# Attention by pairs of heads and 128 queries, with fused mask and maximum and the values' output turned

**Trace summary.** The page is one execution under the profiler, slowest core; times in us unless marked ns, Lnnn a source line. Parts: engine busy times, 40 slices in busy tenths (PEclk is TensorE's granted clock), DMA queues, the critical chain, the costliest instruction groups (busy, mean ns, idle before and its releaser), DMA issues.

```text
span 2320.9 us, 28470 instructions
## 1 busy us (share of the span) xinstructions
PE 2074.5 (89%) x9401; PEld 1499.6 (65%) x9401; DVE 1556.8 (67%) x2378; ACT 1036.6 (45%) x1582; POOL 481.4 (21%) x291
## 2 busy tenths in 40 slices
PE   4999998898388699999999999999869697999998
PEld 3558997676155377777777777777638564555543
DVE  5786666665743598988988898888554476443442
ACT  1002332343012287878787787878324222333331
POOL 0000699872733432332200000000000000000000
PEclk7699999789697899999999999999979897999999
DMA  5003333001021188989898888978303213899997
GB/s 173 0 0 127 128 127 127 1 1 73 0 62 27 28 310 312 342 299 348 313 333 312 334 323 309 345 301 340 144 18 109 83 75 130 340 367 394 379 369 291
DMA packets 97831, 469.61 MB, mean 202 GB/s; under 512 B 25984, under 2 KB 28544, under 8 KB 53472
## 3 DMA queue, kind: packets, MB, share of 16 engines
q1 hardware_dynamic: 78632, 467.07, 53.5%
q0 software_dynamic: 14256, 0.06, 1.5%
q10 hardware_dynamic: 4872, 1.55, 0.3%
HBM read 466.42 MB, written 2.21 MB: 202 GB/s over the span
## 4 chain that ended last, share of the span: by engine, by line
PE 77%; DVE 13%; DMA 4%; issue 3%; ACT 2%; ACTq 1%; DVEq 0%; SPq 0%
PE bank L336 17%; PE bank L338 16%; PE bank L337 16%; PE bank L2041 5%; DMA raw<-in_w_up 3%; PE bank L1716 2%; PE bank L1717 2%; PE bank L1931 2%; PE bank L1756 2%; PE bank L1810 2%; DVE w_lo L331 2%; DVE x_res L1394 2%; PE bank L1855 2%; PE bank L1614 1%; DVE w_lo L470 1%
## 5 line engine op out<-in xcount | busy, mean ns | idle before, releaser
L331 DVE TENSOR_TENSOR w_lo<-raw,w_hi 128x1024 fp32r<-128x1024 f32 x616 | 735.7, 1238 | 260.0 <-ACT w_hi L326 236.3
L326 ACT ACTIVATE w_hi<-raw 128x1024 fp32r<-128x1024 f32 x612 | 633.1, 1057 | 553.6 <-PE bank L338 544.6
L628 POOL DMA_INDIRECT edge_tab<-ew_sum,cell x99 | 189.4, 1913 | 370.6 <-DMA edge_tab<-ew_sum,cell 365.2
L336 PE MATMUL bank<-w_hi,hid_hi 128*120 128x512 f32 x512 | 208.4, 407 | 7.3 <-DVE x_res L1394 6.4
L336 PE MATMUL bank<-w_hi,xe_hi 128*120 128x512 f32 x512 | 208.8, 408 | 1.6 <-DVE xe_lo L1376 1.6
L337 PE MATMUL bank<-w_lo,xe_hi 128*120 128x512 f32 x512 | 202.0, 395 | 0.0
L338 PE MATMUL bank<-w_hi,hid_lo 128*120 128x512 f32 x512 | 201.9, 394 | 0.0
L338 PE MATMUL bank<-w_hi,xe_lo 128*120 128x512 f32 x512 | 201.9, 394 | 0.0
L337 PE MATMUL bank<-w_lo,hid_hi 128*120 128x512 f32 x512 | 201.3, 393 | 0.0
L470 DVE TENSOR_TENSOR w_lo<-raw,w_hi 128x1024 fp32r<-128x1024 f32 (+1 forms) x92 | 99.1, 1098 | 130.1 <-ACT w_hi L465 130.1
L2041 PE MATMUL bank<-raw,act_sb 128*64 128x512 f32 (+1 forms) x704 | 159.7, 606 | 10.8 <-DVE x_res L1394 10.5
(11 more groups left out here) (374 smaller groups left out, 3839.3 us busy)
## 6 DMA issues: line engine op xcount, KB each, us to landing
raw<-in_c_fc SPq DMA_DIRECT2D x128, 1024.0 KB, 5.2
raw<-in_c_proj SPq DMA_DIRECT2D x128, 1024.0 KB, 6.2
raw<-in_w_down SPq DMA_DIRECT2D x80, 1024.0 KB, 9.3
raw<-in_w_up SPq DMA_DIRECT2D x40, 1024.0 KB, 11.7
raw<-in_w SPq DMA_DIRECT2D x10, 1024.0 KB, 5.0
raw<-in_wq SPq DMA_DIRECT2D x4, 1024.0 KB, 7.9
raw<-in_wk SPq DMA_DIRECT2D x4, 1024.0 KB, 4.8
wf<-in_wf SPq DMA_DIRECT2D x1, 4096.0 KB, 14.8
```

The costliest lines, as they stand in the source:

```text
L326: act.activation(w_hi[u % SPL][:], raw[n % RAW][:, u % 2, :], ACT.Copy).then_inc(hi_done, 1)
L331: dve.tensor_tensor(w_lo[u % SPL][:, 0:w], raw[(u // 2) % RAW][:, u % 2, 0:w], w_hi[u % SPL][:, 0:w].bitcast(F32), ALU.subtract).then_inc( ...
L336: pe.matmul(o, lh, rh, start=start, stop=False)
L628: pool.indirect_dma_start(edge_tab, bass.IndirectOffsetOnAxis(ap=cell[:, t:t + 1].bitcast(U32), axis=0), ew_sum[:, t:t + 1], None, bounds_ ...
```

**Old kernel.**

- time, median of three runs: 2309.51 us (2305.7 to 2318.77)
- profiled execution: its own time, span: 2322.64 us, 2320.9 us
- granted TensorE clock, mean: 0.927 of full speed
- busy: TensorE, VectorE, ScalarE, GpSimd: 2074.5, 1556.8, 1036.6, 481.4 us
- first score to first product of the output projection: 402.46 to 527.26 us

**Task.**

```python
# N = 384, H = 16 heads, D = 64
q2 = (q @ wiq.T + biq).reshape(N, H, D).transpose(1, 0, 2)
k2 = (k @ wik.T + bik).reshape(N, H, D).transpose(1, 0, 2)
v2 = (v @ wiv.T + biv).reshape(N, H, D).transpose(1, 0, 2)
scores = jnp.einsum('hnd,hmd->hnm', q2, k2) * scale + mask[None]
attn = jax.nn.softmax(scores, axis=-1)
out = jnp.einsum('hnm,hmd->hnd', attn, v2)
out = out.transpose(1, 0, 2).reshape(N, OUT_F)
return out @ wo.T + bo
...
# the next layer quantises its input and its 1024 x 1024 weight in blocks of 32
wq, ws = _mx_quantize(w2)
wd = (wq * ws[..., None]).reshape(w2.shape)
out = xd @ wd.T + bias
```

**Modification.** A pair of heads is now worked on for 128 queries at a time, so that the attention has 24 such pieces. The two heads' scores use rows 0 to 63 and 64 to 127 of TensorE's array, the two heads' products with the values its columns 0 to 63 and 64 to 127; the values are now the stationary operand and the output comes out turned, so that the turns of the output before its projection are left out. One VectorE instruction adds mask and scores, scales by -1/8 and takes the minimum (the mask is stored times 8); the exponential is taken with scale -1. The division by the sum is made on the shares ahead of the turn. The output of a pair is split in high and low part when it is there. VectorE now makes three steps of the quantisation behind each weight unit instead of one or two, and one behind each piece of attention instead of two behind each head; the wait of the fifth step stays. The tile row_sel and one constant's set-up move to a later place of GpSimd's program.

```diff
@@ -45,6 +46,10 @@
+WHOLE = ()
+SHARED = [c for c in range(QCHUNKS) if c not in WHOLE]
+PAIRS = HEADS // 2
+CHUNKS = PAIRS * NT
...
@@ -344,6 +350,15 @@
+    def turned_by_dve(k):
+        return k % 4 == 3
+
+    def turned_wait(eng, k):
+
+        eng.wait_ge(sem("at_act"), k + 1 - (k + 1) // 4)
+        if k >= 3:
+            eng.wait_ge(sem("at_dve"), (k + 1) // 4)
...
@@ -217,9 +224,8 @@
     q2T = place("q2T", F0, [P, KT, N], F32)
     k2T = place("k2T", PA[0], [P, KT, N], F32)
     v2 = place("v2", PA[2], [P, NT, D], F32)
-    att_s = [place(f"att_s{i}", PB[0] + 4608 * i, [P, NT, N], F32) for i in range(2)]
-    att_t = [place(f"att_t{i}", PB[2] + 4608 * i, [P, NT, N], F32) for i in range(2)]
-    att_o = place("att_o", PA[1], [P, NT, D], F32)
+    att_s = [place(f"att_s{i}", PA[1] + 3072 * i, [P, 2, N], F32) for i in range(3)]
+    att_t = [[place(f"att_t{i}{h}", PB[2 - i] + 4608 * h, [P, NT, N], F32) for h in range(2)] for i in range(2)]
 
     wf = place("wf", WF, [P, KT, D], F32)
     xdT = place("xdT", PA[1], [P, KT, N], F32)

@@ -392,8 +407,10 @@
 
     def weight_chunk(c):
 
-        return (wf[:, c // 2, (c % 2) * HALF:(c % 2 + 1) * HALF], wf_scale[:, c * 16:(c + 1) * 16],
-                wq_t[c % 2], wq_t[2])
+        part = (wf[:, c // 2, (c % 2) * HALF:(c % 2 + 1) * HALF], wf_scale[:, c * 16:(c + 1) * 16])
+        if c in WHOLE:
+            return part + tuple(wq_own)
+        return part + (wq_t[SHARED.index(c) % 2], wq_t[2])
 
     class Moe:
 

@@ -611,10 +625,10 @@
             ins.then_inc(sem("pool_link"), 1)
             pool.wait_ge(sem("pool_link"), links[0])
 
-        for c in range(QCHUNKS):
-            pool.wait_ge(sem("wq_front"), c + 1)
-            for i in range(QFRONT, QSTEPS):
-                quant_step(pool, link, i, *weight_chunk(c), fused=False)
+        for i, c in enumerate(SHARED):
+            pool.wait_ge(sem("wq_front"), i + 1)
+            for step in range(QFRONT, QSTEPS):
+                quant_step(pool, link, step, *weight_chunk(c), fused=False)
             pool.engine_nop().then_inc(sem("wq_done"), 1)
         pool.wait_ge(sem("xq_front"), 1)
         for i in range(QFRONT, QSTEPS):

@@ -711,19 +728,36 @@
         t_stage("wik", k2T, bias_cols["bik"])
         hi_upto(unit_of("wiv") + 12)
 
-        for h in range(HEADS):
-            act.wait_ge(sem("s_ready"), h + 1)
-            for nt in range(NT):
-                act.activation(att_s[h % 2][:, nt, :], att_s[h % 2][:, nt, :], ACT.Exp, bias=nmax[h % 2][:, nt:nt + 1],
-                               accum_out=esum[h % 2][:, nt:nt + 1]).then_inc(sem("exp_done"), 1)
-            for mt in range(2):
-                act.wait_ge(sem("at_pe"), 3 * h + mt + 1)
-                if h >= 2:
-                    act.wait_ge(sem("av_pe"), h - 1)
-                act.activation(att_t[h % 2][:, mt, :], bank[3 * (h % 2) + mt][:, 0:N], ACT.Copy) \
+        def turned_out(c):
+
+            p, nt = c // NT, c % NT
+            for hd in range(2):
+                k = 2 * c + hd
+                if turned_by_dve(k):
+                    continue
+                act.wait_ge(sem("at_pe"), k + 1)
+                if p >= 2:
+                    act.wait_ge(pe_bank, PE_BANK.after("to", p - 1))
+                act.activation(att_t[p % 2][hd][:, :, nt * P:(nt + 1) * P],
+                               bank[4 + k % 3][:, 0:N].rearrange("p (m n) -> p m n", m=NT), ACT.Copy) \
                     .then_inc(sem("at_act"), 1)
 
-        transposed_in("to", pair_hi[0])
+        def pair_high(p):
+            act.wait_ge(pe_bank, PE_BANK.after("to", p + 1))
+            act.activation(pair_hi[0][:, p, :], bank[7][:, 0:N], ACT.Copy).then_inc(act_evac, 1)
+
+        for c in range(CHUNKS):
+            b = c % 3
+            for hd in range(2):
+                act.wait_ge(sem("s_ready"), 2 * c + hd + 1)
+                act.activation(att_s[b][:, hd, :], att_s[b][:, hd, :], ACT.Exp, bias=nmax[b][:, hd:hd + 1], scale=-1.0,
+                               accum_out=esum[b][:, hd:hd + 1]).then_inc(sem("exp_done"), 1)
+            if c:
+                turned_out(c - 1)
+            if c >= 5 and c % NT == 2:
+                pair_high((c - 5) // NT)
+        turned_out(CHUNKS - 1)
+        pair_high(PAIRS - 1)
         hi_upto(unit_of("wo") + 12)
 
         layer_std(1)

@@ -945,20 +979,26 @@
             while at[0] < u:
                 split_lo(dve, at[0])
                 at[0] += 1
-                quantised_weight(1 + (at[0] % 4 == 0))
+                quantised_weight(3)
 
         fronts = [None]
 
+        plan = [(c, i) for c in range(QCHUNKS) for i in range(QSTEPS if c in WHOLE else QFRONT)]
+
         def quantised_weight(steps):
 
             for _ in range(steps):
-                if fronts[0] is not None and fronts[0] < QCHUNKS * QFRONT:
-                    c, i = fronts[0] // QFRONT, fronts[0] % QFRONT
-                    if i == QFRONT - 1 and c >= 2:
-                        dve.wait_ge(sem("wq_done"), c - 1)
-                    quant_step(dve, link, i, *weight_chunk(c))
-                    if i == QFRONT - 1:
-                        dve.engine_nop().then_inc(sem("wq_front"), 1)
+                if fronts[0] is not None and fronts[0] < len(plan):
+                    c, i = plan[fronts[0]]
+                    if c in WHOLE:
+                        quant_step(dve, link, i, *weight_chunk(c))
+                    else:
+                        n = SHARED.index(c)
+                        if i == QFRONT - 1 and n >= 2:
+                            dve.wait_ge(sem("wq_done"), n - 1)
+                        quant_step(dve, link, i, *weight_chunk(c))
+                        if i == QFRONT - 1:
+                            dve.engine_nop().then_inc(sem("wq_front"), 1)
                     fronts[0] += 1
 
         def half_stats(h):

@@ -1124,39 +1165,55 @@
         n_stage("wiv", add_bias(v2, brow[0]))
 
 
-        def head_scores(h):
-            dve.wait_ge(sem("sc_pe"), h + 1)
-            if h >= 2:
-                dve.wait_ge(sem("at_pe"), 3 * (h - 1))
-            for nt in range(NT):
-                ins = dve.scalar_tensor_tensor(att_s[h % 2][:, nt, :], bank[3 * (h % 2) + nt][:, 0:N], HD ** -0.5,
-                                               att_mask[:, nt, :], ALU.mult, ALU.add)
-            link(ins)
-            dve.tensor_reduce(nmax[h % 2][:], att_s[h % 2][:], AX.X, ALU.max, negate=True).then_inc(sem("s_ready"), 1)
-
-        def head_out(h):
-            dve.wait_ge(sem("av_pe"), h + 1)
-            dve.tensor_tensor(att_o[:, :, h * HD:(h + 1) * HD],
-                              bank[6 + h % 2][:, 0:NT * HD].rearrange("p (t d) -> p t d", d=HD),
-                              erec[h % 2][:].unsqueeze(2).broadcast_to([P, NT, HD]), ALU.mult) \
-                .then_inc(sem("o_ready"), 1)
-
-        head_scores(0)
-        for h in range(HEADS):
-            if h + 1 < HEADS:
-                head_scores(h + 1)
-            dve.wait_ge(sem("at_pe"), 3 * h + 3)
-            if h >= 2:
-                dve.wait_ge(sem("av_pe"), h - 1)
-            dve.tensor_copy(att_t[h % 2][:, 2, :], bank[3 * (h % 2) + 2][:, 0:N]).then_inc(sem("at_dve"), 1)
-            if h >= 2:
-                dve.wait_ge(sem("o_ready"), h - 1)
-            link(dve.reciprocal(erec[h % 2][:], esum[h % 2][:]))
-            if h:
-                head_out(h - 1)
-            quantised_weight(2)
-        quantised_weight(QCHUNKS * QFRONT)
-        head_out(HEADS - 1)
+        def chunk_scores(c):
+
+            b, nt = c % 3, c % NT
+            dve.wait_ge(sem("sc_pe"), c + 1)
+            if c >= 3:
+                dve.wait_ge(sem("at_pe"), 2 * (c - 3) + 2)
+            for hd in range(2):
+                dve.tensor_tensor_reduce(att_s[b][:, hd, :], bank[2 * (c % 2) + hd][:, 0:N], att_mask[:, nt, :],
+                                         -1.0 / SCORE_LIFT, 2.0 * BIG, ALU.add, ALU.min,
+                                         nmax[b][:, hd:hd + 1]).then_inc(sem("s_ready"), 1)
+
+        def chunk_shares(c):
+
+            b = c % 3
+            for hd in range(2):
+                dve.wait_ge(sem("exp_done"), 2 * c + hd + 1)
+                link(dve.reciprocal(erec[b][:, hd:hd + 1], esum[b][:, hd:hd + 1]))
+                dve.tensor_scalar(att_s[b][:, hd, :], att_s[b][:, hd, :], erec[b][:, hd:hd + 1], None, ALU.mult) \
+                    .then_inc(sem("p_ready"), 1)
+
+        def turned_out(c):
+
+            p, nt, k = c // NT, c % NT, 2 * c + 1
+            dve.wait_ge(sem("at_pe"), k + 1)
+            if p >= 2:
+                dve.wait_ge(pe_bank, PE_BANK.after("to", p - 1))
+            dve.tensor_copy(att_t[p % 2][1][:, :, nt * P:(nt + 1) * P],
+                            bank[4 + k % 3][:, 0:N].rearrange("p (m n) -> p m n", m=NT)).then_inc(sem("at_dve"), 1)
+
+        def pair_low(p):
+            dve.wait_ge(act_evac, ACT_EVAC.after("to", p + 1))
```

(123 more changed lines are left out.)

**Effect.** The kernel now needs 4.2% more time.

The changed kernel took 2420.29 us (median of four runs, 2417.13 to 2421.83) against 2314.14 us for the kernel before beside it: a ratio of 1.042, with a 95% interval of 1.037 to 1.047, 106 us slower. The forecast was 2362 us. Between the two profiled executions the difference is 99.2 us: that of the kernel before (2322.64 us) lay 8.5 us above its median, that of the changed kernel (2421.83 us) 1.5 us.

The account below looks back on a forecast made before the run. It took TensorE, fed weight units by VectorE, to bound the projections, with GpSimd's chunks now holding VectorE, and VectorE's work to bound the new attention. Sum: 2309.5 + 93 - 40, about 2362 us, range 2330 to 2390.

Parts of the forecast that it names:

- VectorE waiting for GpSimd from the third chunk on: Projections ahead of the attention: a chunk's fifth step waits for GpSimd, 15.1 us a chunk against 7 us, holding weight units.
- The size of the loss: Projections ahead of the attention: GpSimd's fourteenth chunk ends at 453 us, so the projections end about 93 us later.
- the buffers: Projections ahead of the attention: four buffers hide some 12 us of the delay in weight units.
- The attention: Attention: 24 pieces of some 3.2 us on VectorE plus 8 us filling and draining make 85 us, 40 less.
- The overlap of the two heads: Attention: scores and values of two heads lie in different rows or columns of the array, so they can overlap.
- Later stages stay: Stages behind the attention: no change in their time.
- The strongest other side: Projections: VectorE's wait falls into slack, only the attention's gain is left, about 2270 us; chance of faster 0.09.

**Why the prediction was right in direction and wrong in size.**

**The main cause.** VectorE now makes three steps of the second weight's quantisation behind each weight unit. The fifth step of a chunk waits in VectorE's order until GpSimd has finished the chunk before the last, so that weight units, and TensorE behind them, go at GpSimd's pace. The changed kernel waits 14 times and 121.7 us there, and the first score of the attention comes 115.5 us later; the new attention gives 16.8 us of that back. With this one line alone put into the kernel before, the first score came at 518.6 us instead of 402.5 and the time was 2421 us, the changed kernel's 2420; with four buffers instead of two it came 28 us earlier, though the steps behind a unit stayed three. The prediction had VectorE waiting for GpSimd from the third chunk on, the weight units held up behind that wait, and the units free again after 14 chunks. This step was right in mechanism, place and count, and with it the direction. Two terms of its sum were not: the loss ahead of the attention was taken 22 us too small and the gain in it 23 us too large.

**The size of the loss: 93 us forecast, 115.5 measured.** The prediction took 15.1 us for GpSimd's chunk, from a stretch that ran into the attention, and so the fourteenth chunk's end at 453 us. It came at 471.8 us, by 16.5 us a chunk; that is 19 of the missing 22 us. The rest is the buffers: units were free again 125 us later than before, and the first score came 115.5 us later, so that 9.5 us were hidden, not 12, and the sum rounded down by one. What a chunk takes moves with what VectorE does beside it. In the kernel before, eight chunks from 249.6 to 396.8 us took 18.4 us each, with VectorE busy for 64% of the time; in the changed kernel it is 16.5 us, with VectorE busy for 46%; and in the changed kernel with the old one or two steps behind each unit, the last chunk took 14.7 us (552.1 to 566.8) beside an idle VectorE. In the attention, where much of VectorE's input is in PSUM, it is 15.1 us. The Trainium skill, SBUF — State Buffer, "SBUF: two separate sides", says that VectorE and GpSimd share one port pair as an exclusive lock, which goes to whichever starts first: a GpSimd instruction, or a VectorE instruction with two SBUF inputs or in a two-port mode. By that rule the price of a chunk depends on what VectorE does beside it, and the rows of these stretches agree. Neither row of the kernel before would have given the term: 18.4 us a chunk would have put the fourteenth chunk's end at 499 us. The measured 16.5 us lie between its two rows.

**The attention: 40 us forecast, 16.8 measured.** This step failed. The prediction added up VectorE's work for a piece, 3.2 us, and took it for the time of a piece. VectorE was busy for only 57.65 of the 108 us, 2.4 us a piece, but a piece took 4.5 us, since TensorE's order put the turns ahead of the next scores: scaling, turns, scores and mask then follow one another on two engines, each waiting for the other. With the scores issued ahead of the turns, nothing else changed, the attention took 73.6 us, 3.1 us a piece; three pieces at a granted clock of 1.00 took 11.7 us before that exchange and 8.6 us after it. By an estimate from the two chains about 10 of the 34 us won go with a clock that was higher on the whole (0.95 against 0.81), the rest is the order's. With GpSimd quiet in both, the old attention took 110.8 us and the new one 108.0: the new form had 2.8 us to show, at a clock of 0.81 against 0.87, and 14 of the 16.8 us came as well when the old attention was only freed of the quantisation. The prediction's 40 us held both in one number, the new form and an attention with no quantisation beside it.

**The overlap of the two heads.** The prediction assumed that the products of two heads, in different rows of the array, can overlap, and for the scores this holds. The scores of two heads, 64 rows each, take 0.87 us at the upper clock, 0.44 us a product, where in the old form three of one head took 2.18 us, 0.73 us each. It shortened TensorE's turn in the alternation, but the new form also put a scaling into it, and as long as the two engines took turns the sum was nearly that of before.

**Later stages stay: right.** The difference between the profiled executions is 98.7 us at the first product of the output projection and 99.2 us at the end. The medians differ by 7 us more, since the profiled execution of the kernel before lay 8.5 us above its median and that of the changed kernel 1.5 us.

**The strongest other side**, that VectorE's wait falls into slack, did not come about, and couldn't: GpSimd's 16.5 us stand against 7 us in which VectorE reaches the next wait. Putting back the old one or two steps behind each weight unit in the changed kernel is no full cure either: its attention, with one step behind each piece, took 129.0 us, GpSimd ended its last chunk at 566.8 us, the reload of x, which starts only then, held VectorE for 34.3 us, and the kernel was 0.6% slower than before (0.3 to 0.9%). That the pace is too high in one stage and too low in the next is one and the same fault: it isn't matched to GpSimd's 15 to 18 us a chunk.

**What to carry to other kernels.**

Work handed to a slower engine through two buffers has one natural rate; steps fed faster than that turn into waits in the feeder's queue, and everything behind them in the queue goes at the slow engine's pace. Before work moves forward, compare the time between two of its waits with the slow engine's time for one item, read beside the load that the feeder will then put on it (14.7 to 18.4 us for the same chunk here). And a sum of an engine's busy time is a bound, not a period: follow one item around the engines once, and ask whether the next item's input is issued ahead of what waits for this one.

**What the runs showed of the hardware that was not expected.**

A VectorE scaling of 128 x 384 float32 in SBUF took 420 ns when GpSimd was quiet. In the kernel with one or two steps behind each weight unit, the scores ahead of the turns and two steps behind each piece, it took 956 ns on average from 430 to 500 us, with GpSimd at work beside it, and at most 1493 ns in the whole attention; it can outlast the GpSimd instruction that it met. Two lines of VectorE's timeline and two of GpSimd's, from that kernel:

```profile
478.30 1.24 DVE L1185 TENSOR_SCALAR att_s<-att_s,erec 128x384 f32<-128x384 f32 x1
...
481.02 0.56 DVE L1175 CUSTOM_DVE_ANT_0 att_s<-bank,att_mask 128x384 f32<-128x384 f32 x1
```

```profile
478.06 1.27 POOL L388 TENSOR_TENSOR wq_t<-wq_t,wq_t 128x512 f32<-128x512 f32 x1
...
480.76 1.50 POOL L395 TENSOR_SCALAR wf<-wf 128x512 f32<-128x512 f32 x1
```

The scaling that began at 478.30 lasted past the end of GpSimd's step at 479.33, while the masking at 481.02, which reads PSUM, kept its 0.56 us though GpSimd was busy from 480.76 to 482.26. It is one reason for the longer attention beside a busy GpSimd in the new form, which scales 48 times in SBUF, where the old one scaled once per head out of PSUM. The 48 scalings took 42.1 us there, in an attention of 121.9 us, and 32.7 us in the changed kernel with one or two steps behind each unit, whose attention took 129.0 us, against 20.2 us with GpSimd quiet. How much of the 22 and 12.5 us more was on the path was not measured by itself.
